# Shift rows of an attention's second product: from matmuls and vector additions to DMA, in a reordered eight-core kernel

## The chip, the cores and the metric

One Trainium2 chip, all 8 cores, each with four of the 32 batch entries. Times are device microseconds of the slowest core, for one execution of the whole program. TensorE is called PE here, VectorE DVE, ScalarE ACT, GpSimd POOL; SP only issues DMAs.

## The reference

For every batch entry `x` of 375 rows and 128 channels, in float32:

```python
q, k, v = split(x @ qkv_w + qkv_b)                # 8 heads of 16 channels
scores = q @ k.T * scale                          # 375 x 375 per head
M = max(scores, axis=-1) - mean(scores, axis=-1)
chosen = the 93 rows of each head with the largest M
attn = softmax(where(row is chosen, scores, -1e9))   # an unchosen row: the mean of v
x = layernorm(x + (attn @ v) @ out_w + out_b)
x = layernorm(x + gelu(x @ ffn_w1 + b1) @ ffn_w2 + b2)
x = conv of width 3, max pool to 188 rows, elu, layernorm
h = x + (attention over squared distances)(layernorm(x))
h = h + (8 experts of 512 hidden channels, the best 2 of each row weighed)(layernorm(h))
```

The softmax of the first attention needs the maximum of each row of scores twice: to choose rows, and as the shift that is subtracted inside the exponential.

## The kernel before

A core works on its four batch entries b = 0 to 3 as interleaved stages. Each engine has a written-out order (`ORDERS`): a word such as `f1` runs the next step of stage f of batch 1 on that engine. The order is fixed, so an engine that waits in one step holds back all words behind it. The stages are: a (project), p (stack), s (scores), c (choose), f (attention), d (division), k (rest: feed-forward part, convolution, second attention), g (route), m (experts).

*Stack and scores.* For each pair of heads p, stage p builds `stacks[...]`, 128 partitions by 2 by 376: the q part (index 0) and the k part (index 1), two heads in the rows from 0 and from 64 (`HALF`). 48 rows of each half carry the split products; row 48 (`SHIFT`) and row 112 are one more term of the inner product. In the k part they hold 1, which the copy on ACT adds as a bias (L830); in the q part they are to hold minus the maximum. Stage s has 12 units for each batch: two matmuls into PSUM (L499) and one DVE maximum over 125 by 750 elements into `maxes` (L1062).

*Choose.* Batches 0 and 1 are group g = 0, batches 2 and 3 group g = 1 (`CHOICES`). PE turns `maxes` into 16 rows by 375 (L511), DVE copies them to `mrow` (L1068, `choose_rows`), then runs 12 rounds of MAX8 and MATCH_REPLACE8 (L1073, L1077), and a mask goes back over PE and ACT.

*Attention.* The words of f are listed in `ATTENTION`. Z0 on DVE copies the maxima of one batch into `zr` (L1127). B0 and B1 on PE multiply `zr` by a minus identity, six matmuls of 126 columns each (L550), so that minus the maxima stand in rows 48 and 112 of two PSUM banks, and all other rows are zero; B0 and B1 on DVE add these banks to the q parts of the stacks (L1119), two pairs of heads at a time. B1 on PE waits for the first addition when b < 2, since both use the same banks. T0 to T11 are the turned scores (L565), each followed by an exponential on ACT (L850); V0 to V5 multiply with the values (L578); E0 and E1 copy the results out. Batch 0's first B or T also waits until the stacks of all four batches are built, because they share PSUM banks 6 and 7.

*Warming.* `keep_warm` (L428) issues matmuls of ones whose results nobody reads: in some rounds of c, some units of s, some T.

*SP.* After the loads at the start, SP issues only the gate stores and loads of stage g (L398, L405) and the output stores (L414).

Of the kernel before, what the change touches and what calls it, by code (L numbers as in the profile page):

```python
# [6 lines left out]
ALU = mybir.AluOpType  # L7
ACT = mybir.ActivationFunctionType
AX = mybir.AxisListType
F32 = mybir.dt.float32  # L10
# [14 lines left out]
TE = TP + 1  # L25
# [42 lines left out]
ATTENTION = "Z0 B0 B1 T0 T1 T2 T3 V0 T4 T5 V1 T6 T7 V2 E0 T8 T9 V3 T10 T11 V4 V5 E1".split()  # L68
# [24 lines left out]
    "ACT":  # L93
# [12 lines left out]
    "POOL":  # L106
# [4 lines left out]
    "DVE":  # L111
# [49 lines left out]
def audio_tower(nc, a, out):  # L161
    with ExitStack() as ctx:
# [11 lines left out]
        gate_dram = nc.dram_tensor("gate_scratch", [B, E, NB], F32, kind="Internal").ap()  # L174

# [72 lines left out]
        zr = sb("shift_weights", [128, NT, HP, 128], F32R)  # L248
# [16 lines left out]
        def each(name, shape, dt=F32):  # L265
# [43 lines left out]
        s_zr = sem("s_shift_weights_cleared")  # L309
# [9 lines left out]
             "x_turned xT xneg xcT q_proj k_proj v_proj q_hi k_hi v q_rem k_rem q_lo k_lo pair stack scores maxed shifted".split()}  # L319
        T = {n: sem("T_" + n) for n in "turned rows chain mask sel_turned sel".split()}  # L320
        W = {n: sem("B_" + n) for n in
# [57 lines left out]
        def _(sp):  # L379
# [37 lines left out]
            run_in_order("SP", {"g": route, "m": experts})  # L417
# [3 lines left out]
        def _(pe):  # L421
# [105 lines left out]
            def attention(b):  # L527
# [8 lines left out]
                def B_(half):  # L536
                    if half == 0:
                        pe.wait_ge(A["shifted"], b + 1)
                        if b == 0:
                            pe.wait_ge(s_minus, 1)  # L540
                            pe.wait_ge(A["stack"], HP * B)
                            pe.wait_ge(A["v"], B)
                    pe.wait_ge(A["maxed"], UNITS * (B if b == BG else b + 1))
                    if b:
                        pe.wait_ge(W["exp"], UNITS * b if b <= BG else UNITS * b - 1 + half)
                    if half and b < BG:
                        pe.wait_ge(W["masked"], 2 * b + 1)
                    for k in range(2):
                        for t in range(NT):
                            last = mm(ps[:, turned_banks(b, half) + k, TE * t:TE * t + TE], zr[0:TP, t, 2 * half + k, :], minus_id[0:TP, 0:TE],  # L550
                                      start=True, stop=True)
                    last.then_inc(W["bc"], 1)

                def T_(u):
                    j, k = divmod(u, 2)
                    q, t = divmod(j, NT)
                    if u < 2 or q:
                        pe.wait_ge(W["masked"], 2 * b + 1 + (q or b < BG or u))
                    if set_free(u):
# [798 lines left out]
```

## Time and profile before

| what | value |
|---|---|
| time, median of 2 runs | 290.24 us (290.14 to 290.34) |
| the profiled execution's own time | 285.34 us |
| its span (slowest core, 6) | 283.6 us |
| spans of the eight cores | 279.4 to 283.6 us |
| PE busy | 265.4 us, 94%, 1526 instructions |
| DVE busy | 177.3 us, 63%, 520 instructions |
| ACT busy | 164.0 us, 58% |
| chain that ended last | PE 82%, DVE 11%, ACT 2%, DMA 2% |

The span runs from a core's first instruction to its last; the profiled execution's own time is 1.7 us more than it. Busy time of PE counts the warming matmuls too.

### The profile page before, as it was taken

Reading aid. Unit: us, or ns where it says so; the run is one execution under the profiler, and the core shown is the slowest. Engines: PE = TensorE matmul, PEld = TensorE weight load, DVE = VectorE, ACT = ScalarE, POOL = GpSimd, SP = SyncE. Lnnn points to the kernel's source line nnn. Section 1 sums busy time; section 2 is a strip of 40 time slices with the busy share of each in tenths; the row PEclk is TensorE's granted clock in tenths of the full one; section 3 lists DMA queues with packets and bytes.
Section 4 is the critical chain, followed back from the end, with each engine's and each line's share of the span. In section 5 each row is a group of like instructions: output and inputs, shape, how many; then the busy total and the mean of one; then the engine's idle time right before and its main releaser. Section 6 shows DMA issues by size and latency. Waiting matters only on the chain.

```text
span 283.6 us, 4393 instructions; the slowest of 8 cores (279.4 to 283.6 us)
## 1 busy us (share of the span) xinstructions
PE 265.4 (94%) x1526; PEld 187.5 (66%) x1526; DVE 177.3 (63%) x520; ACT 164.0 (58%) x355; POOL 33.0 (12%) x58
## 2 busy tenths in 40 slices
PE   7899998889999988999999999999999999999992
PEld 4565564433454444534655776879889999999991
DVE  0487979785798898774276773548756454443322
ACT  3785764034526754686777758475566645555550
POOL 8340100000101001022113001102000000000000
PEclk9999999758999999999999999999999999999998
DMA  3469910000000000000000002100030000203000
GB/s 105 121 126 306 276 14 1 2 0 0 0 2 0 0 0 3 0 2 0 2 0 2 1 2 65 46 0 0 2 106 20 2 0 26 99 0 93 33 0 14
DMA packets 10909, 10.46 MB, mean 37 GB/s; under 512 B 3228, under 2 KB 7560, under 8 KB 10888
## 3 DMA queue, kind: packets, MB, share of 16 engines
q1 hardware_dynamic: 10888, 10.19, 12.7%
q8 instruction: 12, 0.20, 0.3%
q14 instruction: 9, 0.07, 0.1%
HBM read 9.78 MB, written 0.41 MB: 36 GB/s over the span
## 4 chain that ended last, share of the span: by engine, by line
PE 82%; DVE 11%; ACT 2%; DMA 2%; issue 1%; SPq 0%; ACTq 0%
PE ps L739 15%; PE ps L753 15%; PE ps L428 6%; PE ps L578 6%; PE ps L565 5%; PE ps L499 5%; DVE choose_work L1077 4%; PE ps L483 3%; DVE top_v L1073 3%; PE ps L638 3%; PE ps L659 3%; PE ps L642 3%; PE ps L550 2%; DMA stacking_loaded<-in_stacking 2%; PE ps L599 1%; PE ps L687 1%
## 5 line engine op out<-in xcount | busy, mean ns | idle before, releaser
L957 ACT ACTIVATE moe_hidden<-ps,mb 128x188 f32<-128x188 f32 x128 | 45.4, 413 | 23.9 <-PE ps L739 23.9
L850 ACT ACTIVATE ex<-ps 125x750 f32<-125x750 f32 x48 | 37.3, 794 | 30.3 <-PE ps L565 30.0
L1062 DVE TENSOR_REDUCE maxes<-ps 125x2 f32<-125x750 f32 x48 | 43.8, 934 | 15.3 <-PE ps L499 14.9
L739 PE MATMUL ps<-h2nT,mw 128*128 128x188 f32 x256 | 51.5, 324 | 0.0
L753 PE MATMUL ps<-moe_hidden,mw 128*128 128x188 f32 x256 | 50.9, 324 | 0.0
L739 PEld LDWEIGHTS ps<-h2nT,mw 128*128 128x128 f32 x256 | 42.1, 190 | 1.6 <-issue 0.6
L753 PEld LDWEIGHTS ps<-moe_hidden,mw 128*128 128x128 f32 x256 | 42.2, 190 | 0.7 <-issue 0.2
L1002 POOL TENSOR_TENSOR rstd<-veps,mhalf 94x2 f32<-94x2 f32 (+1 forms) x20 | 15.2, 760 | 138.3 <-DVE veps L1104 138.3
L428 PE MATMUL ps<-ones_f 128*128 128x376 f32 x54 | 27.5, 607 | 1.3 <-POOL ones_f L978 1.2
L1288 DVE SCALAR_TENSOR_TENSOR gated<-ps,mb,gate_bc 128x188 f32<-128x188 f32 x28 | 11.6, 413 | 26.9 <-PE ps L753 26.3
L578 PE MATMUL ps<-ex,v 125*32 125x375 f32 x192 | 20.5, 504 | 0.1
L887 ACT ACTIVATE hT<-ps,b 128x375 f32<-128x375 f32 x16 | 9.2, 573 | 12.9 <-PE ps L638 12.8
L428 PEld LDWEIGHTS ps<-ones_f 128*128 128x128 f32 x54 | 10.4, 225 | 8.6 <-issue 4.8
L638 PE MATMUL ps<-x1c,w 128*128 128x375 f32 x32 | 13.8, 512 | 2.1 <-ACT hT L887 2.0
L565 PE MATMUL ps<-stacks_of_first_group 49*125 49x376 f32 x48 | 11.0, 450 | 2.0 <-ACT ex L850 1.9
L1073 DVE MAX8 top_v<-choose_work 16x8 f32<-16x375 f32 x22 | 11.8, 537 | 0.5
L565 PEld LDWEIGHTS ps<-stacks_of_first_group 49*125 49x125 f32 x48 | 5.1, 199 | 10.4 <-issue 7.6
L1077 DVE MATCH_REPLACE8 choose_work<-top_v,choose_work 16x375 f32<-16x375 f32 x22 | 11.5, 521 | 0.0
L642 PE MATMUL ps<-hT,w 128*128 128x375 f32 x32 | 10.9, 482 | 0.1
L830 ACT ACTIVATE stacks_of_second_group<-ps,ones_of_shifts 128x752 fp32r<-128x752 f32 x8 | 7.1, 886 | 6.2 <-PE ps L483 6.2
L1292 DVE TENSOR_TENSOR moeT<-moeT,gated 128x188 f32<-128x188 f32 x28 | 9.9, 354 | 1.0
L499 PE MATMUL ps<-stacks_of_second_group 48*125 48x376 f32 x48 | 10.3, 430 | 0.0
(197 smaller groups left out, 405.7 us busy)
## 6 DMA issues: line engine op xcount, KB each, us to landing
mw<-in_W SPq DMA_DIRECT2D x1, 2048.0 KB, 10.6
gate_bc<-gate_scratch SPq DMA_DIRECT2D x4, 376.0 KB, 4.8
gate_bc<-gate_scratch SPq DMA_DIRECT2D x4, 282.0 KB, 4.4
x<-in_x SPq DMA_DIRECT2D x4, 187.5 KB
w<-in_ffn_w SPq DMA_DIRECT2D x2, 256.0 KB, 3.8
gate_bc<-gate_scratch SPq DMA_DIRECT2D x4, 94.0 KB, 3.4
out<-h SPq DMA_DIRECT2D x4, 94.0 KB
stacking_loaded<-in_stacking SPq DMA_DIRECT2D x1, 256.0 KB, 5.1
```

The costliest lines, as they stand in the source:

```text
L428: mm(ps[:, bank, 0:NE], ones_f[:, 0:128], ones_f[:], start=True, stop=True)
L499: last = mm(ps[0:TP, score_banks(n) + j, 0:NE], stack_of(b, p, 0)[rows, TP * t:TP * t + TP], stack_of(b, p, 1)[rows, :], start=True, stop= ...
L565: last = mm(ps[0:TP, turned_banks(b, u) + i, 0:NE], stack_of(b, 2 * q + k, 1)[rows, TP * t:TP * t + TP], stack_of(b, 2 * q + k, 0)[rows, : ...
L578: last = mm(ps[32 * i:32 * i + 32, 4, 0:N], v4[b][0:TP, t, QH * q + i, :], ex[0:TP, j % EX, i, 0:N], start=(t == 0), stop=(t == NT - 1))
L638: mm(ps[:, banks[f % len(banks)], 0:N], w1[:, 128 * f:128 * f + 128], x1T[w], start=True, stop=True).then_inc(W[f"f{f}"], 1)
L739: last = mm(ps[:, ring_bank(done), NB * k:NB * k + NB], mw1[:, e, 128 * f:128 * f + 128], h2nT[b][:], start=True, stop=True)
L753: last = mm(ps[:, output_bank(b, e), 0:NB], mw2[:, e, f, :], mh[e % 2][:, f, :], start=(f == 0), stop=(f == NF - 1))
L850: fn(ex[0:TP, j % EX, 2 * k:2 * k + 2, 0:N], ps[0:TP, turned_banks(b, u):turned_banks(b, u) + 2, 0:N], ACT.Exp, scale=1.0 / float(np.sqrt( ...
L957: fn(mh[e % 2][:, f, :], ps[:, ring_bank(2 * done + half), NB * k:NB * k + NB], ACT.Relu, bias=mb1[:, NF * e + f:NF * e + f + 1]).then_inc ...
L1062: vv.tensor_reduce(maxes[0:TP, t, b, 2 * p:2 * p + 2], ps[0:TP, bank:bank + 2, 0:N], AX.X, ALU.max).then_inc(A["maxed"], 1)
L1073: single(vv.max(top_v[rows], src[rows]))
L1077: single(vv.match_replace(dst[rows], top_v[rows], src[rows], -BIG))
```

## The change

Stage c gets the shift rows ready for its two batches at once. When DVE has copied the turned maxima to `mrow`, ACT writes their negative to `neg` (16 rows by 375). SP stores `neg` to a scratch tensor in DRAM, waits for it, and issues two DMAs that write the values straight into rows 48 and 112 of the q parts of the group's stacks. T0 of a batch waits for these DMAs. Z0, B0, B1, `zr`, its clearing on POOL and three semaphores go. All five written orders are new; on PE and DVE the f words of Z0, B0 and B1 are gone.

```diff
-ATTENTION = "Z0 B0 B1 T0 T1 T2 T3 V0 T4 T5 V1 T6 T7 V2 E0 T8 T9 V3 T10 T11 V4 V5 E1".split()
+ATTENTION = "T0 T1 T2 T3 V0 T4 T5 V1 T6 T7 V2 E0 T8 T9 V3 T10 T11 V4 V5 E1".split()
+        shift_dram = nc.dram_tensor("shift_scratch", [len(CHOICES), MROW, N], F32, kind="Internal").ap()
-        zr = sb("shift_weights", [128, NT, HP, 128], F32R)
+        neg = sb("negated_rows", [MROW, N], F32R)
 # SP
+            def choose(g):
+                first, end = CHOICES[g]
+                of_heads = shift_dram[g].rearrange("(b p j) n -> j b p n", b=end - first, p=HP)
+                sp.wait_ge(T["negated"], g + 1)
+                sp.dma_start(shift_dram[g], neg[0:H * (end - first)].bitcast(F32)).then_inc(T["shifts_stored"], 16)
+                sp.wait_ge(T["shifts_stored"], 16 * (g + 1))
+                sp.wait_ge(A["stack"], HP * end)
+                for j in range(2):
+                    row = HALF * j + SHIFT
+                    sp.dma_start(stacks[g][row:row + 1, :, :, 0, 0:N].bitcast(F32), of_heads[j:j + 1]).then_inc(T["shifts"], 16)
+                yield
 # PE, attention(b)
-                def B_(half):
...
-                    for k in range(2):
-                        for t in range(NT):
-                            last = mm(ps[:, turned_banks(b, half) + k, TE * t:TE * t + TE], zr[0:TP, t, 2 * half + k, :], minus_id[0:TP, 0:TE],
-                                      start=True, stop=True)
-                    last.then_inc(W["bc"], 1)
                 def T_(u):
-                    if u < 2 or q:
-                        pe.wait_ge(W["masked"], 2 * b + 1 + (q or b < BG or u))
+                    if u == 0:
+                        pe.wait_ge(T["shifts"], 32 * (CHOICE_OF[b] + 1))
+                        if b == 0:
+                            pe.wait_ge(A["stack"], HP * B)
+                    if u == 1 and b == BG:
+                        pe.wait_ge(A["maxed"], UNITS * B)
 # ACT
             def choose(g):
-                for _ in range(ROUNDS + 2):
+                rows = slice(0, H * (end - first))
+                act.wait_ge(T["rows"], g + 1)
+                if g:
+                    act.wait_ge(T["shifts_stored"], 16 * g)
+                fn(neg[rows], mrow[rows], ACT.Copy, scale=-1.0).then_inc(T["negated"], 1)
+                yield
+                for _ in range(ROUNDS + 1):
                     yield
 # POOL
-            g_.memset(zr[:].bitcast(F32), 0.0).then_inc(s_zr, 1)
 # DVE, choose(g)
+                if g:
+                    dve.wait_ge(T["negated"], g)
 # DVE
-            def attention(b):
-                def B_(half):
...
-                    vv.tensor_tensor(q_rows, shifts, q_rows.bitcast(F32), ALU.add).then_inc(W["masked"], 1)
-                def Z_(_):
...
```

Of the new orders the prediction uses these parts, with the step of a stage written behind its word (c0.0 is the turning of group 0, f0.T0 the first turned scores of batch 0):

```
PE before:  p2.3 s2.0 c0.0 s2.1 c0.1 p3.0 c0.2 p3.1 p3.2 c0.3 s2.2 p3.3 c0.4 f0.B0 c0.5 c0.6 f0.B1 c0.7 c0.8 s2.3 f0.T0
PE after:   s2.0 p2.3 c0.0 p3.0 c0.1 c0.2 p3.1 c0.3 s2.1 p3.2 c0.4 p3.3 c0.5 s2.2 f0.T0 s2.3 c0.6 f0.T1
PE before:  c1.0 d0.4 f1.V2 f1.E0 c1.1 k0.1 f1.T8 c1.2 k0.2 k0.3 d0.5 c1.3 k0.4 d1.0 k0.5 f1.T9 f1.V3 f1.T10 k0.6 f1.T11
            k0.7 f1.V4 f1.V5 f2.Z0 f2.B0 c1.4 f1.E1 d1.1 f2.B1 c1.5 k0.8 f2.T0
PE after:   c1.0 c1.1 f1.V2 k0.1 d0.5 f1.E0 c1.2 f1.T8 k0.2 k0.3 d1.0 k0.4 c1.3 k0.5 f1.T9 c1.4 f1.V3 f1.T10 k0.6 f1.T11
            f1.V4 f1.V5 c1.5 k0.7 f2.T0 d1.1 k0.8
ACT after:  p2.3 c0.0 c0.1 c0.2 p3.0    and later    f1.E0 k0.1 f1.T8 c1.0 d0.5
DVE after:  s2.0 c0.0 c0.1 c0.2 c0.3 c0.4 c0.5 s2.1 c0.6    and    s3.11 c1.0 c1.1 c1.2 c1.3 c1.4 k2.2 c1.5 k3.1 c1.6 c1.7 c1.8 c1.9 k0.4 c1.10 k0.5
SP after:   c0 and c1 stand behind the loads and ahead of the first gate store
```

## Rows read from the trace of the kernel before

**Rows 1.** Spans and mean granted clock of two cores.
```profile
core 5: 279.4 us, clock 0.995
core 6: 283.6 us, clock 0.972
```

**Rows 2.** Stretches of core 6: busy of each engine, PEclk, DMA share, GB/s.
```profile
40.00:50.00 10.00, 7.57 (x34) 4.39 (x32) 8.83 (x21) 4.82 (x7) 0.00 (x0) 1.00 0.00 1
50.00:60.00 10.00, 8.98 (x28) 4.74 (x28) 7.52 (x14) 0.80 (x1) 0.00 (x0) 0.63 0.01 2
...
170.00:230.00 60.00, 59.95 (x355) 51.72 (x354) 34.82 (x138) 38.42 (x105) 6.67 (x9) 1.00 0.09 29
```

**Rows 3.** The same view of core 5, one stretch.
```profile
50.00:60.00 10.00, 7.68 (x36) 3.85 (x34) 9.41 (x19) 2.85 (x4) 0.00 (x0) 1.00 0.01 2
```

**Rows 4.** Groups of instructions by shape: busy, mean ns, idle before and releaser.
```profile
L550 PE MATMUL ps<-minus_id,shift_weights 125*128 125x126 f32 x48 | 7.7, 301 | 1.5 <-DVE stacks_of_first_group L1119 0.9 <-issue 0.5
...
L1119 DVE TENSOR_TENSOR stacks_of_first_group<-ps,stacks_of_first_group 128x750 fp32r<-128x750 f32 x4 | 3.7, 937 | 1.0 <-PE ps L550 1.0
...
L796 ACT ACTIVATE xT<-ps 128x375 f32<-128x375 f32 x4 | 2.0, 488 | 3.9 <-PE ps L442 3.9
```

**Rows 5.** Timeline of core 6, 40 to 58 us: start, length, instruction.
```profile
41.62 0.53 DVE L1068 COPY choose_rows<-ps 16x375 f32<-16x375 f32 x1
...
42.20 0.62 PE L483 MATMUL ps<-q_part_of_odd,stacking 128*128 128x376 f32 x2 [0.69 <-DVE choose_rows L1068]
...
48.99 0.89 ACT L830 ACTIVATE stacks_of_second_group<-ps,ones_of_shifts 128x752 fp32r<-128x752 f32 x1 [1.05 <-PE ps L483]
...
50.09 0.85 PE L550 MATMUL ps<-minus_id,shift_weights 125*128 125x126 f32 x6 [0.50 <-issue]
...
50.78 0.85 PE L428 MATMUL ps<-ones_f 128*128 128x376 f32 x2
...
52.56 1.42 PE L550 MATMUL ps<-minus_id,shift_weights 125*128 125x126 f32 x6 [0.93 <-DVE stacks_of_first_group L1119]
...
57.42 0.67 PE L565 MATMUL ps<-stacks_of_first_group 49*125 49x376 f32 x2
```

**Rows 6.** The chain that ended last, 76 to 135 us: start, us, what.
```profile
79.80 0.82 PE ps L550 x6
...
81.77 0.85 PE ps L550 x6
...
111.98 0.82 PE ps L550 x6
...
113.52 0.67 PE ps L550 x6
...
131.20 0.81 PE ps L550 x6
```

**Rows 7.** Timeline of SP's queue: start, us that the issue takes, what.
```profile
171.98 0.31 SPq L398 DMA_DIRECT2D gate_scratch<-gateT  x1
173.28 1.30 SPq L405 DMA_DIRECT2D gate_bc<-gate_scratch  x3
```

**Rows 8.** Issue to landing of the twelve loads from `gate_scratch`, core 6.
```profile
DMA to landing us min/median/max: 2.9/4.4/5.5
```

**Rows 9.** DMA issues by line: KB, median us to landing.
```profile
mb<-in_b SPq DMA_DIRECT2D x1, 4.0 KB, 16.8
```

**Rows 10.** Timeline of core 6, 95 to 116 us.
```profile
95.47 0.49 PE L511 MATMUL ps<-early,maxes 125*16 125x125 f32 x3
...
105.27 0.78 ACT L850 ACTIVATE ex<-ps 125x750 f32<-125x750 f32 x1
...
108.64 0.61 DVE L1194 SCALAR_TENSOR_TENSOR x1c<-ps,vecs,x1c 128x375 f32<-128x375 f32 x1
...
110.19 1.80 PE L578 MATMUL ps<-ex,v 125*32 125x375 f32 x16
...
115.36 0.43 PE L565 MATMUL ps<-stacks_of_second_group 49*125 49x376 f32 x2
```

More of the change, by code:

```diff
@@ L24 @@
 NT, TP = 3, 125
-TE = TP + 1
 UNITS = HP * NT
@@ L308, in audio_tower @@
         s_clear = sem("s_stacking_cleared")
-        s_zr = sem("s_shift_weights_cleared")
         s_base = sem("s_unchosen_values")
@@ L318, in audio_tower @@
         A = {n: sem("A_" + n) for n in
-             "x_turned xT xneg xcT q_proj k_proj v_proj q_hi k_hi v q_rem k_rem q_lo k_lo pair stack scores maxed shifted".split()}
-        T = {n: sem("T_" + n) for n in "turned rows chain mask sel_turned sel".split()}
+             "x_turned xT xneg xcT q_proj k_proj v_proj q_hi k_hi v q_rem k_rem q_lo k_lo pair stack scores maxed".split()}
+        T = {n: sem("T_" + n) for n in "turned rows negated shifts_stored shifts chain mask sel_turned sel".split()}
         W = {n: sem("B_" + n) for n in
[1 row of a table removed]
[1 row of a table added]
              "f0 f1 f2 f3 g0 g1 g2 g3 ffn2 yT y_turned aggr2 veps2 rstd2 xn2 x2_turned x2T x2_edges conv cp mx emn el "
@@ L415, in experts @@
                 yield
-            run_in_order("SP", {"g": route, "m": experts})
+            def choose(g):
[9 more added lines that the diff above has]
+                yield
+            run_in_order("SP", {"c": choose, "g": route, "m": experts})
             sp.wait_ge(M["out_stored"], 16 * B)
@@ L534, in set_free @@
                     return UNITS * b + u - 1
-                def B_(half):
[L537 to L547, printed above, removed]
-                    for k in range(2):
-                        for t in range(NT):
-                            last = mm(ps[:, turned_banks(b, half) + k, TE * t:TE * t + TE], zr[0:TP, t, 2 * half + k, :], minus_id[0:TP, 0:TE],
-                                      start=True, stop=True)
-                    last.then_inc(W["bc"], 1)
                 def T_(u):
@@ L582, in attention @@
                 for word in ATTENTION:
-                    step = {"B": B_, "T": T_, "V": V_}.get(word[0])
+                    step = {"T": T_, "V": V_}.get(word[0])
                     if step:
@@ L1111, in normalise @@
                 return last
-            def attention(b):
-                def B_(half):
-                    q_rows = stacks[b // BG][:, b % BG, 2 * half:2 * half + 2, 0, 0:N].rearrange("p k (t n) -> p k t n", t=NT)
-                    bank = turned_banks(b, half)
-                    shifts = ps[:, bank:bank + 2, 0:NT * TE].rearrange("p k (t n) -> p k t n", t=NT)[:, :, :, 0:TP]
-                    dve.wait_ge(W["bc"], 2 * b + half + 1)
-                    vv.tensor_tensor(q_rows, shifts, q_rows.bitcast(F32), ALU.add).then_inc(W["masked"], 1)
-                def Z_(_):
-                    dve.wait_ge(A["maxed"], UNITS * (b + 1))
-                    if b:
-                        dve.wait_ge(W["bc"], 2 * b)
-                    else:
-                        dve.wait_ge(s_zr, 1)
-                    vv.tensor_copy(zr[0:TP, :, :, SHIFT:SHIFT + HALF + 1:HALF],
-                                   maxes[0:TP, :, b, :].rearrange("p t (a j) -> p t a j", j=2)).then_inc(A["shifted"], 1)
-                for word in ATTENTION:
-                    step = {"Z": Z_, "B": B_}.get(word[0])
-                    if step:
-                        step(int(word[1:]))
-                    yield
             def division(b):
@@ L1304, in experts @@
                 yield
-            run_in_order("DVE", {"s": scores, "c": choose, "f": attention, "d": division, "k": rest, "g": route, "m": experts})
+            run_in_order("DVE", {"s": scores, "c": choose, "d": division, "k": rest, "g": route, "m": experts})
 def kernel(**inputs):
```

89 rows, old and new, of tables (ORDERS, W) are left out of this document.

## The prediction

> **What bounds the kernel.** I read the cores first. Core 5 needs 279.4 us at a mean clock of 0.995, core 6 needs 283.6 us at 0.972 [rows 1]: the program is the same, so about 4 us of the slowest core's time are clock. Next the page's busy times (the table): PE is busy for 94% of the span and holds 82% of the chain, DVE 63% and 11%. Then the stretches. From 170 to 230 us PE is busy for 59.95 of 60 us [rows 2]: whatever reaches that part earlier ends earlier, and PE work taken away ahead of it is worth its own time. The weak places lie earlier. From 40 to 50 us PE is busy for only 7.57 of 10 us with DVE at 8.83, and from 50 to 60 us core 6 is granted 0.63 of the clock in the mean, part of it at the 1.2 GHz level and part at 2.4, while core 5 is granted all of it [rows 2, 3]. So the bound is PE, with DVE close behind from 40 to about 95 us, where 24 score maxima and the twelve rounds of group 0 stand in its queue.
>
> **What the change takes away.** On PE 48 matmuls in eight blocks of six, 7.7 us of busy time [rows 4]. Their price on the path is not the busy time but how long each block holds the chain. I go block by block.
>
> Batch 0: B0 runs from 50.09 to about 50.78, where the next matmul starts (0.7 us); B1 takes 1.42 us at the low clock and is preceded by a wait of 0.93 us for DVE's addition [rows 5]. The 0.50 us ahead of B0 follows the last copy of a stack, and T0 will pay it instead. Sum 0.7 + 1.4 + 0.9 = 3.0 us. Batch 1: 0.82 + 0.85 = 1.7 us. Batch 2: 0.82 + 0.67 = 1.5 us. Batch 3: 0.81 us for B0 [rows 6]; B1 of batch 3 does not stand in the chain, so PE had time for it there, and I take nothing. Together 3.0 + 1.7 + 1.5 + 0.8 = 7.0 us.
>
> On DVE eight additions of 0.937 us [rows 4] and four small copies go, 7.5 us and more. Half of them stand ahead of the end of the scores, 3.7 us. PE loses 3.0 + 1.7 = 4.7 us over the same stretch. The two agree within 1 us, so DVE doesn't hold back what PE gains; it is what is late next, and if it binds, the gain up to 95 us is 3.7 instead of 4.7 us. The clearing on POOL runs beside the loads and is worth nothing. Z0 on DVE and all Z words on PE likewise.
>
> **What it adds, group 0.** The copy of the turned maxima ends at 42.15 us [rows 5]. The negation on ACT is about 0.49 us, from ACT's nearest row, 375 columns too [rows 4], so it ends near 42.65. On ACT it stands ahead of the copy of p3.0 in the order, and PE's p3.0 now stands ahead of the wait for the copied rows: in the old order that matmul pair waits 0.69 us for `choose_rows` and starts at 42.20 [rows 5]. The pairs of batch 3 alternate with ACT's copies, so moving the first one ahead moves the whole chain: it would be ready for ACT before 42.65 and its copy ends about 0.5 us sooner than now. I credit 0.5 us, bounded by 0 and 0.7.
>
> SP is free, its c0 stands behind the loads alone. The store: `gate_scratch` is issued at 171.98 and SP goes past its wait at 173.28, 1.30 us [rows 7]; the new store is larger, but spread over 16 rows. The two loads follow at 0.43 us each (three issues took 1.30 us [rows 7]). They are of a kind that the trace doesn't show, eight pieces into a single partition. Nearest rows: 2.9 to 5.5 us to landing for the broadcasts from `gate_scratch`, median 4.4 [rows 8], and 16.8 us for a small load of tiny pieces behind two megabytes [rows 9]. I take 4.4: the source is the same and nothing else is in flight (a DMA share of 0.00 [rows 2]). Group 0 lands at 42.65 + 1.30 + 0.43 + 4.4 = 48.8 us, between 47.3 and 49.9. PE can't reach T0 before the last stack: its copy ends at 49.9 now [rows 5], 49.4 then, and s2.2 with its warming stands ahead, some 1.3 us. So T0 asks at about 50.7. Cover: 1.9 us at 4.4, 0.8 at 5.5. Cost nothing; behind T0 on PE stand s2.3 and the rounds' warming, and DVE waits for s2.3, if the cover is gone.
>
> **What it adds, group 1.** Here the new orders matter more. PE's c1.1, which waits for DVE's copy, follows c1.0 directly; f1.V2 no longer lies between. I charge 0.7 us, the wait that the same pair of steps costs at 42.20 [rows 5]. On ACT the negation stands behind k0.1, which holds all four GELUs and two table loads, and behind f1.T8. In the old trace c1.0 starts at 95.47 and the exponential that follows the GELUs at 105.27, ending at 106.05 [rows 10]. Counted on the old clock the negation ends at 106.5, the store at 107.8, the second load is issued by 108.3 and lands at 112.7, between 111.2 and 113.8. PE, in the same count, starts k0.6 after the addition of 108.64 to 109.25, then T11, then V4 and V5, which end at 110.19 + 1.80 = 112.0 [rows 10], and there asks for f2.T0 (T0 stood at 115.36 with both blocks, their waits and a warming ahead of it). So the load is late by 0.7 us, from nothing to 1.8. Behind T0 stand d1.1 and k0.8. The same wait in DVE's queue, for the negation, is long over. Charge 0.7.
>
> The Trainium skill, DMA: Bandwidth & Descriptors, Anatomy of one DMA, puts the fixed part of one DMA at about 2.0 us, mostly waiting for the receipt of the last write, and calls HBM the slowest target. The store's row, 1.30 us into DRAM [rows 7], is below that. By the page's 2.0 us twice group 1 would land at about 111.0, the charge of 0.7 would go, and the sum would be 6.8.
>
> **Sum.** 7.0 + 0.5 - 0.7 - 0.7 = 6.1 us. Against the profiled execution's own time: 285.34 - 6.1 = 279.2, 2.1% less. The median shown is 4.9 us above that execution, for no reason the rows give; by difference it becomes 284.1, by ratio 284.0. I say 284.0.
>
> **Rival 1, the clock recovers as well.** Core 6 starts c1.0 at 95.47 us, and 4.2 us separate the spans of cores 5 and 6 [rows 1, 10]. The low stretch begins while PE idles around B0 and B1. With both gone, and T and V there five microseconds sooner, it may be shorter on the slowest core. For it: on core 5 the same code keeps the full clock [rows 3]. Against it: the idle time from 40 to 50 us [rows 2], from the alternation with ACT, stays, and one slow core in eight sets the time. Half of the 4.2 us to all of it: 280 to 282, say 281. Chance 0.2.
>
> **Rival 2, the gain is given back.** DVE's chain of rounds (c1.0 to c1.10 ahead of k0.5) is as long as before, 13 us from 95.47 to 108.64 [rows 10], and PE's removed blocks were partly filler. If DVE sets the stretch to 95 us (3.7), and the blocks of batches 2 and 3 turn into waits for k0 and k1, with the charges kept, 3.7 + 0.5 - 1.4 = 2.8 us remain: 287.4. Also here belongs that the program doesn't do what it says, the new orders bringing more than the edit. Chance 0.24.
>
> **Rival 3, slower: the loads into one partition are slow.** PE stands at T0 until they land. Group 0 bears 50.7 - 42.65 - 1.30 - 0.43 = 6.3 us from issue to landing, group 1 bears 112.0 - 108.3 = 3.7. Each microsecond over is paid in both, against 6.1 + 0.7 = 6.8 us of gain without lateness: (t - 6.3) + (t - 3.7) = 6.8 gives t = 8.4 us. At 11 us, midway between 5.5 and 16.8 [rows 8, 9], it is 4.7 + 7.3 - 6.8 = 5.2 us slower: 295.4; at 16.8 us 307. Idle PE may lower the clock on top. Against it: nothing else is in flight at 45 us, and the 16.8 us stood behind two megabytes. Chance 0.06.
> By the Trainium skill, DMA: Bandwidth & Descriptors, Why a DMA increments its semaphore by 16 and not by 1, a DMA from SP uses the largest number of engines up to 16 that divides the outermost sizes of both sides. That would be two engines here, and speaks for this rival. No row here shows such a load.
>
> **How the numbers follow.** My forecast 0.5, the rivals 0.2, 0.24 and 0.06. The forecast's own range is 281.5 to 286.5 (credit 0 to 0.7, lateness 0 to 1.8, DVE binding, an order's luck of 1 us). The range 278 to 290 takes in rivals 1 and 2 whole and leaves out rival 3 and a further drift of the clock. A measurement of this kernel tells about 2% from no change, 5.8 us, that is 284.4. Faster by over 2%: rival 1 and somewhat over half of the forecast, 0.2 + 0.31 = 0.51. Slower by over 2%, above 296: most of rival 3, 0.05. Within 2%: the rest, 0.44.
>
> **What would show it.** Right: T0 of batch 0 about 6 us sooner, right behind the last stack's copy and s2.2; c1.0 4 to 5 us sooner; the shift loads landing 3 to 5.5 us after issue; a wait of under 2 us at f2.T0; PE about 8 us less busy and unbroken from 160 us on. Wrong: a wait ahead of f0.T0 that ends with a DMA; a wait of several microseconds at f2.T0; c1.0 no sooner than before with DVE busy throughout; a low clock at another place; or PE gaps past 110 us where the blocks stood.

## The result and the profile after

The changed kernel takes 279.93 us in the median of 11 runs (278.83 to 281.73), the kernel before beside it 290.22 us (284.83 to 301.32). The ratio is 0.9815, 95% interval 0.9761 to 0.9869: 1.9% faster, at the bound of what the measurement tells from no change. (The kernel before has runs of two kinds, near 285 and near 290 us, the latter with a core at a mean clock of 0.95 to 0.96; ratios compare the former, to which the profiled 285.34 us belongs.) The profiled execution of the changed kernel takes 280.4 us, 4.9 less than that of before. The forecast was 284.0 us for the median, with a range of 278 to 290 that holds the result, and 6.1 us between the profiled executions.

Spans and clocks of two cores after, the slowest and the best; rows 1 show two of before.

```profile
core 2: 278.5 us, clock 0.979
...
core 4: 272.3 us, clock 0.994
```

The best core fell by 7.1 us (279.4 to 272.3), the worst by 5.1 (283.6 to 278.5), and the slowest core is another. The stretches of core 2, the slowest, answer to [rows 2]:

```profile
40.00:50.00 10.00, 8.61 (x46) 5.63 (x45) 8.87 (x15) 6.17 (x10) 0.00 (x0) 1.00 0.01 3
50.00:60.00 10.00, 8.91 (x37) 4.73 (x38) 9.56 (x23) 4.57 (x6) 0.00 (x0) 1.00 0.02 3
```

The clock of 0.63 from 50 to 60 us is gone, on every core. PE is as full as before from 170 to 230 us, busy for 59.97 of 60 us.

To see where time came from and went, I take five marks on each core: c0.0 (the turning of the maxima of group 0), T0 of batch 0, c1.0, T0 of batch 2, and the first matmul of the experts. The stretches between them, from the start times of their rows:

```
                     c0.0   to T0 b0  to c1.0  to T0 b2  to experts   from there to the last start
before, core 5       41.6     14.6     35.0      19.9      42.9         120.0
before, core 6       40.7     16.8     38.1      19.9      42.9         120.0
after,  core 4       42.2      9.8     34.5      17.5      42.9         120.1
after,  core 2       46.7      9.8     34.5      19.0      42.9         120.3
```

Worst against worst: 6.0 us lost before c0.0, then 7.0 + 3.6 + 0.9 gained, nothing in the fourth stretch, and 0.3 lost behind it. Core 5 is before without a low clock, core 4 is after without one: there the gain behind c0.0 is 4.8 + 0.5 + 2.4 = 7.7 us. Ahead of c0.0 the eight cores of before lie at 40.6 to 41.6 us, and those of after at 42.2, 42.6, 43.2, 44.4, 45.0, 46.5, 46.7 and 47.6. This loss stood nowhere in my prediction.

Its rows, core 2 after, 12 to 20 us (start, length, instruction, in brackets the idle time ahead and what ended it):

```profile
16.24 0.55 POOL L996 TENSOR_TENSOR lam<-euler,lam 128x1 f32<-128x1 f32 x1 [7.59 <-DMA wo<-in_out_w]
...
16.82 0.15 DVE L1156 TENSOR_SCALAR lam<-lam 128x1 f32<-128x1 f32 x1 [8.37 <-POOL lam L996]
...
18.25 2.64 DVE L1063 TENSOR_REDUCE maxes<-ps 125x2 f32<-125x750 f32 x3
...
19.24 0.68 PE L509 MATMUL ps<-stacks_of_first_group 48*125 48x376 f32 x2 [3.78 <-DVE maxes L1063]
```

The same step on POOL waits in before as well, at 14.57 us on core 2:

```profile
14.57 0.55 POOL L995 TENSOR_TENSOR lam<-euler,lam 128x1 f32<-128x1 f32 x1 [4.58 <-DMA wo<-in_out_w]
```

There nobody stands behind it: DVE's old order has k0, whose first step takes lambda, behind the twelfth score maximum. The new order has it as its first word. POOL's wait is for the semaphore of a whole group of constant loads, of which the output weights (`wo`) landed last by the profile. So all score maxima queue behind these loads, and PE behind the maxima.

Part of the loss is clock. Stretches of core 2, and then of core 4, of the changed kernel (PEclk stands ahead of the last two numbers, 0.74 and 0.58 against 1.00):

```profile
15.00:20.00 5.00, 1.22 (x5) 0.44 (x3) 3.04 (x8) 1.40 (x3) 2.46 (x3) 0.74 0.65 133
20.00:25.00 5.00, 5.00 (x19) 3.57 (x20) 2.21 (x4) 2.32 (x4) 0.00 (x0) 0.58 0.76 236
```

```profile
15.00:20.00 5.00, 3.23 (x17) 2.13 (x17) 4.01 (x8) 2.49 (x5) 1.41 (x2) 1.00 0.79 116
```

Cores 4, 5 and 6 keep the full clock from 15 to 25 us, and on each of them c0.0 comes 28.3 us after POOL's step. The other five have a lower clock there, and c0.0 comes 29.8 to 31.1 us after it.

The changed steps themselves, core 4 after: group 0 on PE, the queue of SP, and the weight loads at T0 of batch 2.

```profile
51.25 0.87 PE L438 MATMUL ps<-ones_f 128*128 128x376 f32 x2
52.05 0.44 PE L561 MATMUL ps<-stacks_of_first_group 49*125 49x376 f32 x2
```

```profile
43.88 0.35 SPq L419 DMA_DIRECT2D shift_scratch<-negated_rows  x1
45.41 1.40 SPq L424 DMA_DIRECT2D stacks_of_first_group<-shift_scratch  x2
98.27 0.32 SPq L419 DMA_DIRECT2D shift_scratch<-negated_rows  x1
99.77 1.25 SPq L424 DMA_DIRECT2D stacks_of_second_group<-shift_scratch  x2
```

```profile
103.23 0.30 PEld L438 LDWEIGHTS ps<-ones_f 128*128 128x128 f32 x2 [0.61 <-DMA stacks_of_second_group<-shift_scratch]
```

```profile
101.51 1.79 PE L574 MATMUL ps<-ex,v 125*32 125x375 f32 x16
103.24 0.90 PE L438 MATMUL ps<-ones_f 128*128 128x376 f32 x2
```

Group 0 waits for no DMA. Group 1 seems to wait 0.61 us, but that is the weight queue (PEld). The matmuls ahead end at 101.51 + 1.79 = 103.30 us and the next starts at 103.24: the array did not stand still.

### The profile page after: what moved, and what is told of

Same layout as the page of the kernel before. It is cut to its first block, busy times and chain, and to the rows that moved or that the text cites. A ratio compares the mean times of both kernels' runs of the same rounds, so it can differ in the third digit from the quotient of the medians.

```text
span 278.5 us, 4255 instructions; the slowest of 8 cores (272.3 to 278.5 us)
## 1 busy us (share of the span) xinstructions
PE 256.8 (92%) x1478; PEld 181.7 (65%) x1478; DVE 169.6 (61%) x508; ACT 164.1 (59%) x357; POOL 32.2 (12%) x57
## 4 chain that ended last, share of the span: by engine, by line
PE 76%; DVE 9%; ACT 6%; SPq 3%; DMA 2%; issue 1%; POOL 0%; ACTq 0%
PE ps L749 15%; PE ps L735 15%; PE ps L574 5%; PE ps L438 4%; PE ps L561 4%; PE ps L509 4%; PE ps L634 4%; PE ps L638 4%; ACT ex L852 3%; PE ps L493 3%; PE ps L655 3%; DVE choose_work L1080 2%; DVE top_v L1076 2%; DMA wo<-in_out_w 2%; DVE maxes L1063 2%; PE ps L595 2%
## 5 line engine op out<-in xcount | busy, mean ns | idle before, releaser
L1063 DVE TENSOR_REDUCE maxes<-ps 125x2 f32<-125x750 f32 x48 | 43.2, 934 | 9.6 <-PE ps L509 9.4
L438 PE MATMUL ps<-ones_f 128*128 128x376 f32 x54 | 25.6, 575 | 1.5 <-POOL ones_f L980 1.2
L1268 DVE SCALAR_TENSOR_TENSOR gated<-ps,mb,gate_bc 128x188 f32<-128x188 f32 x28 | 11.5, 411 | 20.9 <-PE ps L749 17.9
L438 PEld LDWEIGHTS ps<-ones_f 128*128 128x128 f32 x54 | 10.2, 218 | 9.8 <-issue 5.7
L634 PE MATMUL ps<-x1c,w 128*128 128x375 f32 x32 | 14.5, 536 | 2.1 <-ACT hT L889 2.0
L509 PE MATMUL ps<-stacks_of_first_group 48*125 48x376 f32 x48 | 9.3, 433 | 3.8 <-DVE maxes L1063 3.8
L1174 DVE SCALAR_TENSOR_TENSOR x1c<-ps,vecs,x1c 128x375 f32<-128x375 f32 x4 | 2.4, 608 | 14.1 <-PE ps L638 14.1
L561 PE MATMUL ps<-stacks_of_first_group 49*125 49x376 f32 x48 | 9.7, 401 | 1.1 <-ACT ex L852 0.7
L561 PEld LDWEIGHTS ps<-stacks_of_first_group 49*125 49x125 f32 x48 | 4.4, 181 | 9.1 <-ACT ex L852 5.3
```

The costliest lines, as they stand in the source:

```text
L438: mm(ps[:, bank, 0:NE], ones_f[:, 0:128], ones_f[:], start=True, stop=True)
L509: last = mm(ps[0:TP, score_banks(n) + j, 0:NE], stack_of(b, p, 0)[rows, TP * t:TP * t + TP], stack_of(b, p, 1)[rows, :], start=True, stop= ...
L561: last = mm(ps[0:TP, turned_banks(b, u) + i, 0:NE], stack_of(b, 2 * q + k, 1)[rows, TP * t:TP * t + TP], stack_of(b, 2 * q + k, 0)[rows, : ...
L634: mm(ps[:, banks[f % len(banks)], 0:N], w1[:, 128 * f:128 * f + 128], x1T[w], start=True, stop=True).then_inc(W[f"f{f}"], 1)
L1063: vv.tensor_reduce(maxes[0:TP, t, b, 2 * p:2 * p + 2], ps[0:TP, bank:bank + 2, 0:N], AX.X, ALU.max).then_inc(A["maxed"], 1)
```

## The experiments

Each ran beside the kernel before on one chip. Theory A is that of the prediction with the early loss added; B, C and D are told in the expectations. The variants ran on several chips, so a difference of a few tenths of a microsecond between two variants is read from the stretches of their cores too.

**1. lambda_back**

```diff
 # order of DVE
-k0 s0 s0 s0 k1 s0 s0 s0 s0 s0 s0 k0 s0 s0 m0 s0 ...
+s0 s0 s0 k1 s0 s0 s0 s0 s0 s0 s0 s0 m0 s0 k0 k0 ...
```

> The changed kernel with one edit in VectorE's order: the first two k0 steps, the first of which waits for lambda from GpSimd and so for the load of the output weights, go behind the last score maximum of batch 0, where the first one stood in the old order. Theory A (this wait at the head of the queue is the early loss): c0.0 near 41 us on all eight cores instead of 42.2 to 47.6, the wait of the first maxima gone, and 274 to 276.5 us against 279.9. Theory B (the loss comes from the new early order of TensorE and ScalarE): c0.0 stays at 42 to 47 us and the time at 279 to 281 us. Theory D (the time won early is lost later in waits for weights or for VectorE): c0.0 near 41 us, but 278 to 280 us.

273.52 us in the median (273.41 to 273.70, 6 runs), ratio 0.9602 (0.9572 to 0.9633). c0.0 stands at 39.9 to 40.5 us on all eight cores. Core 2:

```profile
12.87 1.78 DVE L1063 TENSOR_REDUCE maxes<-ps 125x2 f32<-125x750 f32 x2 [4.00 <-PE ps L509]
14.40 0.55 POOL L996 TENSOR_TENSOR lam<-euler,lam 128x1 f32<-128x1 f32 x1 [6.27 <-DMA wo<-in_out_w]
```

The first maxima now run 5.4 us sooner, while POOL still waits for the same DMA, 6.27 us. Theory A is right and somewhat too small (it had 274 to 276.5): two words of an order were worth 6.4 us (279.93 to 273.52). All that was won at 40 us is there at the end, so D falls.

**2. lambda_front**

```diff
 # order of DVE, the kernel before
-s0 s0 s0 m0 s0 s0 ...  s0 k0 m0 k1
+k0 s0 s0 s0 m0 s0 s0 ...  s0 m0 k1
```

> The kernel before with one word moved: VectorE's first k0 step, which waits for lambda, goes from behind the last score maximum of batch 0 to the front of its queue. Theory A: c0.0 at 42 to 47.6 us instead of 40.6 to 41.6, and 1 to 6 us slower than the kernel before, 286 to 291 us against its faster runs. Theory B: no difference, 285 to 290 us as before with c0.0 at 41 us.

291.79 us (290.25 to 295.93, 4 runs), ratio 1.0205 (1.0105 to 1.0305). c0.0 moves to 42.2 to 48.3 us. This is the same loss put into the kernel before, so it needs nothing of the change; the median is just above Theory A's 286 to 291. How much a core loses isn't proportional to its wait: in the changed kernel lambda is 2.3 us later on core 2 than on core 4 (14.53 us), c0.0 4.5. The other 2.2 us are the low clock behind the wait (30.5 us from POOL's step to c0.0 instead of 28.3).

**3. edit_old_order**

```diff
 # the changed code with the five old orders
-ORDERS of the change
+ORDERS of before, without the words of Z0, B0, B1
+ACT: the first c0 behind p2.3, the first c1 behind f1.T8
+SP: 15 c0, 15 c1 ahead of the fourth g0
```

> The changed code (no shift blocks on TensorE, shift rows by DMA) under the old orders of all engines, with only the removed words taken out, the group's negation put behind the copy of p2.3 (group 0) and behind f1.T8 (group 1), and the store and loads on SP. Theory A (the removed blocks and waits are the gain, the new orders cost 1 to 6 us early): c0.0 near 41 us on all cores as before, T0 of batch 0 near 51 us, and 277 to 280 us in the median, that is as fast as the changed kernel or up to 3 us faster. Theory B (the new orders bring most of it): c0.0 near 41 us too, but the removed blocks turn into waits, and 283 to 286 us. Theory C (the granted clock is what is gained): no low clock at 50 to 66 us on any core and 280 to 282 us, with the stretches on undisturbed cores shorter by less than 4 us.

281.24 us (280.45 to 281.74, 4 runs), ratio 0.9871 (0.9826 to 0.9916): 4.1 us under the 285.34 of before. At full clock the four stretches take 11.3, 34.5, 19.2 and 42.9 us; on cores 3, 4 and 7 the third takes 20.0, with a clock of 0.69 from 102 to 107 us. So under the old orders the edit alone brings 3.3 + 0.5 us ahead of c1.0, 0.7 in the third stretch and nothing in the fourth. Where the block of batch 3 went is to be seen from T0 of batch 2 to T0 of batch 3. The stretch of core 5 of before and PE's waits in it:

```profile
111.10:131.50 20.40, 19.60 (x119) 9.24 (x118) 13.29 (x45) 14.48 (x23) 3.67 (x7) 1.00 0.00 1
```

```profile
PE ps L638 <- ACT hT L887: 0.7, 1, 0.7
```

The same two views of core 4 of this kernel:

```profile
107.00:127.40 20.40, 18.52 (x107) 7.76 (x106) 10.67 (x42) 14.77 (x24) 3.61 (x7) 1.00 0.00 1
```

```profile
PE ps L634 <- ACT hT L889: 1.9, 3, 0.7
```

PE is busy for 1.1 us less, the stretch is 20.40 us as before, and waits for ACT's `hT` rose from 0.7 to 1.9 us: the block had been filling a gap. Theory A (277 to 280) and B (283 to 286) both miss; the truth lies between. C's 280 to 282 holds the time, but not its clock. With the edit in place, the new orders with lambda back bring another 7.7 us of the median (281.24 to 273.52), and the new orders as they stand 1.3 (281.24 to 279.93). At full clock it is 4.5 us by the edit (the four stretches) and 3.2 by the orders (1.5 in the first, 1.7 in the third), beside about 0.9 us by which c0.0 comes sooner (40.6 to 41.7 us here, 39.9 to 40.5 in lambda_back). What is left of the 7.7 is mostly the clock that this kernel loses. A low clock also showed on cores 1 and 5 behind 50 us, which I had not expected of C: core 1 had 0.80 from 50 to 60 and 0.69 from 60 to 70 us, with PE busy for 8.64 and 10.00 us of ten. Core 2 had 0.83 from 50 to 60 us. On cores 0 and 6 it fell later: 0.81 and 0.82 from 120 to 130 us, with 46.1 us for the last stretch instead of 42.9. Every core had a low clock somewhere; cores 0 and 1, the slowest, span 279.5 us, some 4 us more than core 7.

**4. order_no_edit**

```diff
 # the code of before with the five new orders; removed words put back:
 # PE  f_b: Z0 B0 one to four words ahead of T0, B1 right ahead of it
 # DVE f0: Z0 behind s0.11, B0 behind c0.8, B1 behind s2.2
 # DVE f1: Z0, B0 behind s3.2, B1 behind s3.3; f2, f3 likewise near k0.7, k0.12
-no f_b.Z0 f_b.B0 f_b.B1
+f_b.Z0 f_b.B0 f_b.B1 for b = 0 to 3
```

> The old code (shift blocks and additions kept) under the new orders, the removed words put back close ahead of T0 of each batch. Theory A: the early loss shows (c0.0 at 42 to 47 us, depending on the core), the blocks cost 1.4 to 3 us each batch as before, and the time is 286 to 293 us, no better than the kernel before. Theory B (the orders bring the gain): 280 to 284 us. Theory C: a low clock again near 50 to 66 us behind the blocks of batch 0, some 285 to 292 us.

313.64 us (309.29 to 321.81, 6 runs), ratio 1.0952 (1.0852 to 1.1052), far above all three expectations. Core 1, 50 to 70 us:

```profile
50.00:60.00 10.00, 5.86 (x28) 3.69 (x27) 9.52 (x24) 3.00 (x4) 0.00 (x0) 0.93 0.01 2
60.00:70.00 10.00, 8.97 (x23) 4.46 (x24) 4.94 (x10) 2.21 (x3) 0.00 (x0) 0.50 0.00 0
```

PE is busy for 5.86 of 10 us with DVE at 9.52, and then the clock falls to the 1.2 GHz level (PEclk 0.50), and once more from 90 to 110 us (0.50 and 0.51). The places of the words put back are my choice, and lambda still stands at the front of DVE, so the 313.64 is no price of the orders as such. Shortly ahead of T0, PE waits for the additions that stand behind the rounds in DVE's queue, 1.70 us here and 1.03 again behind it:

```profile
59.94 1.51 PE L552 MATMUL ps<-minus_id,shift_weights 125*128 125x126 f32 x6 [1.70 <-DVE stacks_of_first_group L1121]
```

In this placing the new orders bring nothing without the edit. Whether another placing would, or this one with lambda back, was not tried, so the rival that the orders bring most is not excluded by this run.

**5. neg_early** (on lambda_back)

```diff
 # order of ACT
-... k0 f1 c1 ...
+... c1 k0 f1 ...
```

> As lambda_back, and in ScalarE's order the negation of group 1 moves ahead of k0.1 with its GELUs and table loads. Theory A: the wait of 0.6 us for the shift loads at f2.T0 goes, and 0.3 to 0.6 us with it against lambda_back, 274 to 276 us. Rival: what is late next takes it (k0.1 itself starts up to 1 us later behind the wait for VectorE's copy), no difference or up to 0.5 us slower than lambda_back.

274.00 us (273.57 to 274.03, 6 runs), ratio 0.9616 (0.9585 to 0.9647), 0.5 above lambda_back. The loads are 9 us early now, and the weight queue shows the same gap in the same place, core 7:

```profile
101.12 0.30 PEld L438 LDWEIGHTS ps<-ones_f 128*128 128x128 f32 x2 [0.61 <-issue]
```

Only the name behind the arrow changed, so the gap is not made by the DMA, and the 0.7 us that I charged for the load were no cost. That the weights wait for the long run of matmuls ahead is my reading of the rows. The rival (no difference or up to 0.5 us slower) held. The negation, 0.50 us ahead of the GELUs, is: from c1.0 to T0 of batch 2 it takes 17.9 us instead of 17.5.

**6. no_shifts** (on lambda_back)

```diff
-act: negation    sp: store, two loads    dve, act, pe: the waits for them
```

> As lambda_back (273.5 us), without the negation, the store, the loads and the three waits for them: the shift of the scores ahead of the exponential is left out altogether, so this kernel computes attention without it, and every other instruction stays. Theory A, as the prediction charged it: group 0 costs nothing, group 1 its 0.6 us wait at f2.T0 and nothing else, so 272.7 to 273.2 us. Rival (the wait of 0.6 us stands in a place where another would stand, as the early negation showed): 273.3 to 273.7 us.

273.48 us (272.89 to 273.51, 6 runs), ratio 0.9580 (0.9556 to 0.9604), against 273.52: without negation, store, loads and waits nothing is faster. The stretches agree as well: 9.7 to 9.8 us to T0 of batch 0 and 17.5 us from c1.0 to T0 of batch 2 on all eight cores, where lambda_back has 9.8 and 17.5. The gap on the weight queue is still there, core 5:

```profile
101.65 0.30 PEld L429 LDWEIGHTS ps<-ones_f 128*128 128x128 f32 x2 [0.61 <-issue]
```

What the change adds costs nothing in both groups, and the rival had it.

**7. slow_loads** (on lambda_back)

```diff
                 sp.wait_ge(T["shifts_stored"], 16 * (g + 1))
+                for i in range(2):
+                    sp.dma_start(spare_dram[g], neg[...]).then_inc(T["spared"], 16)
+                    sp.wait_ge(T["spared"], ...)
```

> As lambda_back (273.5 us), but in each group two more stores of the same rows, each waited for, stand between the store and the two loads of the shift rows, so that the rows land 3.0 us later (2 times 1.5 us). Theory A (group 0 has a cover of about 1.9 us, group 1 none): T0 of batch 0 stands 1.1 us for a DMA, T0 of batch 2 about 3.6 us, and 277 to 278 us. Rival (the waits only take the place of others, for VectorE's maxima and k0): 274 to 275.5 us. Rival (idle TensorE lowers the clock on top): 279 us and more with a granted clock under 0.99 on most cores.

278.71 us (278.66 to 278.73, 4 runs), 5.2 above lambda_back. Core 5, its SP queue, its two waits, and the stretches behind the second:

```profile
46.43 1.39 SPq L429 DMA_DIRECT2D stacks_of_first_group<-shift_scratch  x2
...
100.86 1.25 SPq L429 DMA_DIRECT2D stacks_of_second_group<-shift_scratch  x2
```

```profile
49.47 0.90 PE L443 MATMUL ps<-ones_f 128*128 128x376 f32 x2 [0.31 <-DMA stacks_of_first_group<-shift_scratch]
...
103.73 1.13 PE L443 MATMUL ps<-ones_f 128*128 128x376 f32 x2 [2.39 <-DMA stacks_of_second_group<-shift_scratch]
```

```profile
100.00:105.00 5.00, 2.49 (x20) 0.67 (x12) 2.68 (x11) 0.93 (x2) 0.85 (x1) 0.93 0.05 11
105.00:110.00 5.00, 5.00 (x19) 3.20 (x20) 2.23 (x8) 1.95 (x4) 0.00 (x0) 0.50 0.00 0
```

With loads issued 3.05 us later (46.43 for 43.38) T0 of batch 0 waits 0.31 us, so the cover of group 0 is some 2.7 us, and its 0.3 us are made up by c1.0. In group 1 PE stands for 2.39 us, and then the clock falls to the 1.2 GHz level: on cores 1 and 5 to 7 the stretch to the experts grows from 42.9 to about 46 us. 2.5 to 2.7 + 3 us is the measured 5.2 within 0.5. The time lies between Theory A (277 to 278) and the rival with the clock (279 and more), and the latter holds in kind: the idle time costs its own length about once more in clock.

**8. before_warm** (the kernel before)

```diff
-WARM_ROUNDS = ((1, 3, 5, 7, 9, 11), (1, 5, 9))
+WARM_ROUNDS = ((1, 3, 4, 5, 7, 9, 11), (1, 5, 9))
```

> The kernel before with one more warming pair in round 4 of group 0, between the blocks B0 and B1 of batch 0, where TensorE waits 0.93 us for the shift addition. The pair takes 0.79 to 0.90 us, so it fills the wait. Theory C (a good part of what the change gains is the clock that its blocks and waits cost in some cores): the low clock at 50 to 66 us becomes rare, the runs at 290 us and above go, and the median falls to 282 to 285 us with c0.0 to the last turning of maxima at about 50 us on all cores. Theory A alone (the blocks' time on the path is the gain, the clock a side matter): median within 1 us of the kernel before beside it, low clocks as often as before.

282.76 us (ten runs, nine of them 282.15 to 283.62, one 326.07), ratio 0.9914 (0.9878 to 0.9949). Core 3, around the blocks of batch 0:

```profile
50.21 0.85 PE L550 MATMUL ps<-minus_id,shift_weights 125*128 125x126 f32 x6 [0.50 <-issue]
50.91 1.48 PE L428 MATMUL ps<-ones_f 128*128 128x376 f32 x4
52.68 0.85 PE L550 MATMUL ps<-minus_id,shift_weights 125*128 125x126 f32 x6 [0.30 <-DVE stacks_of_first_group L1119]
```

The wait of 0.93 us shrank to 0.30, B1 starts no later, and the stretch from c0.0 is 14.6 us on all cores, where it was 16.1 to 16.8 on five of eight. One pair of idle matmuls brings 0.9% to the kernel before, without the change. Theory C is right for this part: of what the change brings to the slowest core, the clock is a part, and it could be had without it. On core 5 the clock fell all the same (0.94 from 50 to 60 us, 0.89 to 70).

**9. warm_more** (on lambda_back)

```diff
-WARM_UNITS = ((), (), (2, 6, 10), (2, 6, 10))
+WARM_UNITS = ((), (), (2, 6, 9, 10), (2, 6, 10))
```

> As lambda_back, with one more warming pair ahead of score unit 9 of batch 2, in the 0.6 us wait for VectorE's maxima near 58 us. In lambda_back three cores of eight have a low clock there, and a stretch from T0 of batch 0 to T0 of batch 1 of 23.2 us instead of 21.6. Theory C (idle ahead of it lets the clock fall, and only on these cores): 21.6 us on all cores, 272.2 to 273.0 us. Rival (the pair costs its own time, or the clock falls all the same): 273.4 to 274.4 us.

274.82 us (274.69 to 274.93, 6 runs), 1.3 slower. The pair came to stand at 62.24 us on core 5, behind the wait that it was meant for, which stayed:

```profile
59.55 0.43 PE L509 MATMUL ps<-stacks_of_second_group 48*125 48x376 f32 x2 [0.62 <-DVE maxes L1063]
...
62.24 0.90 PE L438 MATMUL ps<-ones_f 128*128 128x376 f32 x2
```

It cost its own time, 1.0 us from T0 of batch 0 to T0 of batch 1 on most cores, and two cores still had the low clock. Theory C (272.2 to 273.0) and its rival (273.4 to 274.4) both miss.

**10. warm_moved** (on lambda_back)

```diff
 # order of PE; c0.12 has a warming pair, s2.7 waits
-f0.T5 s2.7 c0.11 c0.12 s2.8
+f0.T5 c0.11 c0.12 s2.7 s2.8
```

> As lambda_back, with two words of TensorE's order moved: rounds 10 and 11 of group 0, the second with its warming pair, go from behind score unit 7 of batch 2 to ahead of it, where TensorE idles 0.62 us for VectorE's maxima. No work is added. Unlike warm_more, whose pair came to stand behind that wait (near 62.2 us, the wait at 59.5 us as before), this fills it. Theory C (the idle lets the clock fall on some cores): a stretch from T0 of batch 0 to T0 of batch 1 of 21.6 us or less on all cores and 272.2 to 273.2 us. Rival (the idle moves to the next score unit, VectorE sets the pace, the clock falls on some cores all the same): 273.4 to 274.5 us.

272.79 us (272.58 to 272.85, 6 runs), ratio 0.9574 (0.9549 to 0.9598), the lowest median of all, 0.7 us under lambda_back. The intervals of the two ratios overlap, but the times do not (lambda_back has 273.41 to 273.70), and the stretches show where the gain lies. On core 5:

```profile
58.17 0.90 PE L438 MATMUL ps<-ones_f 128*128 128x376 f32 x2
59.00 0.44 PE L509 MATMUL ps<-stacks_of_second_group 48*125 48x376 f32 x2
59.71 0.44 PE L509 MATMUL ps<-stacks_of_second_group 48*125 48x376 f32 x2 [0.27 <-DVE maxes L1063]
```

The wait of 0.62 us is 0.27, and the stretch to T0 of batch 1 is 21.3 us on all eight cores. In lambda_back it was 21.6 on five and 23.2 on three of them, such as core 3:

```profile
55.00:60.00 5.00, 4.15 (x18) 1.58 (x14) 4.90 (x9) 1.64 (x3) 0.00 (x0) 0.92 0.00 0
60.00:65.00 5.00, 5.00 (x29) 1.62 (x28) 4.06 (x9) 1.28 (x2) 0.00 (x0) 0.74 0.00 0
```

## Why the prediction was right or wrong

**The time.** The range and "faster or same" held; the 284.0 itself missed by 4.1 us. The step that failed is "The median shown is 4.9 us above that execution ... by difference it becomes 284.1". That gap belonged to the kernel before. The changed kernel's median is within 0.5 us of its profiled execution. The sum against the profiled execution, 6.1 us for a measured 4.9, came out near only because its errors cancel: 7.7 us gained instead of 6.1 at full clock, 5.3 more of clock on the worst core, and 6.0 + 1.5 us lost. That the sum lies so near is luck.

**What was not in it: the new order's first word.** I walked c1.0, c1.1, the negation and SP through the new orders, but not the start of DVE's. Experiments 1 and 2 show this from both sides, some 6.4 us each.

**Batch 0, 3.0 us and the credit of 0.5.** On the old orders 3.3 us at full clock (14.6 to 11.3). The 3.0 came near this by a low clock in the sum: B1's 1.42 us is core 6's, and core 5 at full clock has 0.69 us from B1 to the next matmul (53.54 to 54.23), as for B0, which with the wait makes 2.3. The rest is the 0.50 us ahead of B0, which is not paid again, and some 0.4 us by which the three warming pairs between are shorter back to back. The new order takes the stretch to 9.8, 1.5 more where I credited 0.5. Its last rows on core 4, edit_old_order first, then lambda_back (L438 warms, L561 is T0):

```profile
49.35 2.06 PE L438 MATMUL ps<-ones_f 128*128 128x376 f32 x6
52.53 0.43 PE L561 MATMUL ps<-stacks_of_first_group 49*125 49x376 f32 x2
```

```profile
48.33 0.79 PE L438 MATMUL ps<-ones_f 128*128 128x376 f32 x2
50.36 0.44 PE L561 MATMUL ps<-stacks_of_first_group 49*125 49x376 f32 x2
```

From c0.0 (41.21 and 40.54 us) to the end of p3.3, where these rows start, it takes 8.14 and 7.79 us: 0.35 us for the earlier p3, within the 0 to 0.7 of my credit. From there to T0 it takes 3.18 and 2.03 us: 1.15 us, since two warming pairs of group 0's rounds and s2.3 now stand behind T0. I had printed these orders and not counted this. It is no mere shift of the mark, as the stretch behind it stays at 34.5 us.

**Batches 1 to 3, 1.7 + 1.5 + 0.8 us.** These were too large for the edit: 0.5, then 0.7 at full clock, then nothing in the old orders. "If DVE binds, the gain is 3.7 instead of 4.7" holds there in number, to 0.1 (3.3 + 0.5); that DVE is what binds was not tried apart. Rival 2 had the mechanism for batch 3, a block turned into a wait, shown in experiment 3. What the new orders add lies in the first stretch, 1.5 us, and the third, 1.7 at full clock, where d1.1 and k0.8 now stand behind T0 of batch 2 and the stretch behind it stays at 42.9. By median it is 281.24 with the edit alone, 313.64 with the orders (in my placing of the old words), 273.52 with both and lambda back. Behind the edit the orders bring nearly as much (3.2 + 0.9 us at full clock) as the edit did (4.5), and more in the median. So the terms should not have been added block by block.

**Rival 1, the clock.** I gave it 0.2 as a bonus of 3 us. It is a main part: worst against worst 2.2 us to T0 of batch 0 and 3.1 us to c1.0. It was hidden by the early loss, and by new low stretches on some cores (core 2 of after, 0.58 from 20 to 25 us, and 0.83 from 90 to 100 us, 19.0 instead of 17.5 us). The sign "a low clock at another place" was seen.

**What it adds.** Group 0: nothing, cover 2.7 us where I had 1.9. Group 1: the 0.7 charged for the load was nothing (experiment 6). I had the landing at 17.2 us behind c1.0 and the end of V5 at 16.5. On core 4 V5 ends at 16.7 (103.30 - 86.58); the loads, with the 2.6 us below, landed at about 15.8, so the term that was too large is the 4.4 us. The 0.7 for c1.1 is there as a wait of 0.63 us; whether it costs its length was not tried:

```profile
87.70 0.84 PE L574 MATMUL ps<-ex,v 125*32 125x375 f32 x8 [0.63 <-DVE choose_rows L1071]
```

**Rival 3, slow loads.** It did not happen. With PE waiting for them in slow_loads, the landing can be read: 103.73 - 0.3 for the weights, less 100.86 is 2.6 us from the first issue, 2.0 from the second, under the 2.9 to 5.5 of [rows 8]. The store lands in 1.5 us. The Trainium skill, DMA: Bandwidth & Descriptors, Anatomy of one DMA, has about 2.0 us fixed for a DMA issued by GpSimd, while these come from SP; the loads are near it, the store is below, and the measurement decides. How many engines carried these loads no run here shows. The place of group 1 was right, though: a load 3 us later cost 5.2.

## What to carry to other kernels

When an order is written anew, read the first words of every queue against the loads at the start, before pricing the edit: one early step that waits for a DMA holds everything behind it on its engine. Price a removed block by the wait that comes in its place, and look for the cheapest thing that could fill the same hole: here one warming pair did part of the change's work. Count also what a new order moves behind the step that you time. Don't carry the gap between a profiled run and the median over to another kernel.

## What the runs showed of the hardware

- An idle time reported on the weight queue need not be one of the array: 0.61 us at one place with a DMA as its end, and with "issue" as its end when the DMA was early or left out, with the same 17.5 us around it when left out. The Trainium skill, TensorE: Matmul & The Clock Gate, says in its table at the top that the queue pulls weight loads ahead of matmuls in flight; the trace agrees (the load starts at 103.23 us, the matmuls ahead end at 103.30).
- The granted clock is lost on some cores and kept on others at the same place of one program. PE idle for 1.43 us in 50 to 55 us (core 5 of before) kept 1.00, while core 6, idle for 1.02 us, had 0.77 and then 0.50 until 65 us. With 0.6 us less of idle time seven of eight cores kept 1.00 from 50 to 60 us (experiment 8), and with 0.35 less idle time in one wait all eight had the same stretch (experiment 10).
- PE idle for 2.4 us cost about 3 us more at the 1.2 GHz level behind it (experiment 7).
- A DMA of 16 rows into DRAM landed in 1.5 us (43.88 to 45.41), and two of eight pieces into one partition in some 2.6 us from the first issue (experiment 7).
